# One-hot tables on GpSimd and a negated, pre-scaled query in a fused attention kernel

**Profile.** The page is one execution under the profiler, slowest core; times in us unless marked ns, Lnnn a source line. Parts: engine busy times, 40 slices in busy tenths (PEclk is TensorE's granted clock), DMA queues, the critical chain, the costliest instruction groups (busy, mean ns, idle before and its releaser), DMA issues. The chain is left out here.

```text
span 833.8 us, 17771 instructions
## 1 busy us (share of the span) xinstructions
PE 643.8 (77%) x6846; PEld 442.1 (53%) x6901; DVE 477.6 (57%) x1613; ACT 351.2 (42%) x973; POOL 151.3 (18%) x250
## 2 busy tenths in 40 slices
PE   4459896889968989698889536998893993598980
PEld 2236554665546746366566336787682593233350
DVE  1696845766657767568566332444437236335767
ACT  2535435464354654545544402333225135533345
POOL 1420006200053000350000061001335023011003
PEclk9659956989759998589899757999996597799995
DMA  8022020020200201002000162000131000003601
GB/s 283 0 78 77 2 78 1 3 78 2 78 1 2 78 2 52 28 2 79 2 3 3 42 207 85 2 26 17 27 84 51 0 2 0 0 1 78 127 1 51
DMA packets 23450, 36.10 MB, mean 43 GB/s; under 512 B 6724, under 2 KB 15048, under 8 KB 22344
## 3 DMA queue, kind: packets, MB, share of 16 engines
q1 hardware_dynamic: 21832, 32.73, 12.7%
q0 software_dynamic: 1536, 2.23, 0.9%
HBM read 29.54 MB, written 5.28 MB: 42 GB/s over the span
## 5 line engine op out<-in xcount | busy, mean ns | idle before, releaser
L689 ACT ACTIVATE P<-P,mx 128x256 f32<-128x256 f32 (+1 forms) x96 | 49.2, 513 | 141.0 <-DVE mx L882 141.0
L864 DVE TENSOR_TENSOR Gs<-bank,GT 128x512 f32<-128x512 f32 x96 | 66.1, 689 | 60.7 <-PE bank L450 56.4
L469 PE MATMUL bank<-KL,QT 128*128 128x128 f32 (+1 forms) x256 | 57.4, 312 | 15.0 <-ACT Vg L682 10.5
L450 PE MATMUL bank<-OH,KG 128*128 128x512 bf16 x155 | 49.2, 415 | 10.3 <-DVE mx L882 7.2
L469 PEld LDWEIGHTS bank<-KL,QT 128*128 128x128 f32 x256 | 45.8, 224 | 18.9 <-ACT Vg L682 6.4
L506 PE MATMUL bank<-C,P 128*128 128x128 f32 (+1 forms) x128 | 44.3, 346 | 7.5 <-ACT P L689 7.5
L500 PE MATMUL bank<-C,Gs 32*128 32x32 f32 x384 | 44.1, 237 | 3.3 <-ACT Vg L682 3.3
L678 ACT ACTIVATE PT<-bank 128x256 f32<-128x256 f32 (+1 forms) x128 | 44.2, 345 | 4.3 <-PE bank L508 3.2
L484 PE MATMUL bank<-Gs,QT 128*32 128x128 f32 x768 | 43.9, 303 | 0.0
L500 PEld LDWEIGHTS bank<-C,Gs 32*128 32x128 f32 x384 | 33.2, 146 | 17.9 <-issue 10.6
L877 DVE CUSTOM_DVE_ANT_0 P<-bank,C 128x256 f32<-128x256 f32 (+1 forms) x96 | 40.5, 422 | 3.2 <-PE bank L484 3.2
(11 more groups left out here) (348 smaller groups left out, 1630.8 us busy)
## 6 DMA issues: line engine op xcount, KB each, us to landing
BC<-idxd SPq DMA_DIRECT2D x8, 1536.0 KB, 6.3
GB<-gt_d SPq DMA_DIRECT2D x8, 512.0 KB, 14.1
W<-L_ffn_W SPq DMA_DIRECT2D x2, 1024.0 KB, 6.9
ys_d<-Ys SPq DMA_DIRECT2D x23, 64.0 KB, 1.5
xs_d<-zero SPq DMA_DIRECT2D x5, 256.0 KB, 7.2
XT<-x_features SPq DMA_DIRECT2D x4, 256.0 KB, 7.7
result<-X SPq DMA_DIRECT2D x4, 256.0 KB, 2.3
C<-shape_constants SPq DMA_DIRECT2D x1, 800.0 KB, 8.3
```

The costliest lines, as they stand in the source:

```text
L450: t = pe.matmul(bk[:, :], part, one, start=(n == 0), stop=(n == len(terms) - 1))
L469: t = pe.matmul(bk[:, 0:near], rows, m.KL[:, q, s0:s0 + near], start=True, stop=True)
L689: act.activation(Pk, Pk if far else bank[RING["score", k]][:, 0:width], ACT.Exp, scale=SCALE, bias=m.mx[:, k % SLOTS["P"], 1:2], accum_out ...
L864: v.tensor_tensor(m.Gs[:, f % SLOTS["Gs"], :].rearrange("p (t k) -> p t k", k=32), bank[RING["gather", k]][:, :].rearrange("p (t k) -> p t ...
```

**Starting point.**

| what | value |
| --- | --- |
| time, median of 3 runs | 832.88 us (832.78 to 835.7) |
| profiled execution: its time, its span | 835.57 us, 833.8 us |
| busy share of TensorE, VectorE, ScalarE, GpSimd | 77%, 57%, 42%, 18% |
| mean granted TensorE clock | 0.834 |
| tables OH on VectorE, whole kernel | 96, mean 363 ns, 34.8 us |
| exponentials of far steps | 96, mean 513 ns; ScalarE idle before them 141.0 us, released by the maximum (L882) |

**Computes.**

```python
_, idx = jax.lax.top_k(I, kk)                      # kk = 96, local keys forced in
key_c = (c_kv @ W_uk)[bi, idx].reshape(...)
value = (c_kv @ W_uv)[bi, idx].reshape(...)
kr_sel = (x @ W_kr)[bi, idx]
key_r = _pope(kr_sel, angles_k[None, None, :, :])
scores = (jnp.einsum('bhld,bhlkd->bhlk', q_c, k_c) + jnp.einsum('bhld,blkd->bhlk', q_r, key_r)) * scale
attn = jax.nn.softmax(scores.astype(jnp.float32), axis=-1)
out = jnp.einsum('bhlk,bhlkd->bhld', attn, v)
```

**Change tried.** The copies of the turned queries into QT multiply by -SCALE. The scores thus come out negated and scaled: masks are +1e30, the maximum becomes a minimum, which is itself the bias of the exponential, and the multiplication of the maximum by -SCALE is gone. The tables OH are made by GpSimd, at the start of turn k for step k+3, in six slots instead of three. The tables OH2 stay on VectorE, with a semaphore and three slots of their own.

```diff
-            act.activation(dst, filled()..., ACT.Copy).then_inc(s["prep_act"], 1)
+            act.activation(dst, filled()..., ACT.Copy, scale=-SCALE).then_inc(s["prep_act"], 1)
...
-        act.activation(Pk, ..., ACT.Exp, scale=SCALE, bias=m.mx[:, k % SLOTS["P"], 1:2],
+        act.activation(Pk, ..., ACT.Exp, scale=-1.0, bias=m.mx[:, k % SLOTS["P"], 0:1],
...
-SLOTS = {"OH": 3, "Gs": 4, "Vg": 5, "P": 4, "PT": 3}
+AHEAD_OH = 3
+SLOTS = {"OH": 6, "OH2": 3, "Gs": 4, "Vg": 5, "P": 4, "PT": 3}
...
 (sp_attention, before the load of BC for b)
             sp.wait_ge(s["oh"], FAR[STEP_OF[b - 2, 15]] + 1)
+            sp.wait_ge(s["oh2"], 4 * (b - 1))
...
 (pe_attention, gather)
         pe.wait_ge(s["oh"], f + 1)
+        if r >= 12:
+            pe.wait_ge(s["oh2"], 4 * b + r - 11)
...
 (dve_attention, one_hot)
-        t = v.tensor_scalar(m.OH[:, slot, :], at, c("iotap")[:, few:few + 1], None, ALU.is_equal)
-        if t0 >= 192:
-            few = 4 if t0 < 224 else 2
-            t = v.tensor_scalar(m.OH2[:, slot, :], at, c("iotap")[:, few:few + 1], None, ALU.is_equal)
-        t.then_inc(s["oh"], 1)
+        v.tensor_scalar(m.OH2[:, n % SLOTS["OH2"], :], m.BC[:, b % 2, (t0 - 64) * 32:(t0 - 64) * 32 + 512],
+                        c("iotap")[:, few:few + 1], None, ALU.is_equal).then_inc(s["oh2"], 1)
...
 (dve_attention, score)
-                                   scale=1.0, scalar=LOW, op0=ALU.add, op1=ALU.max, accum_out=mx[:, 0:1]).then_inc(dv.up(), 1)
+                                   scale=1.0, scalar=HIGH, op0=ALU.add, op1=ALU.min, accum_out=mx[:, 0:1]).then_inc(s["mx"], 1)
         else:
-            v.tensor_reduce(mx[:, 0:1], bk[:, 0:width], AX, ALU.max).then_inc(dv.up(), 1)
-        v.wait_ge(dv.sem, dv.n)
-        v.tensor_scalar(mx[:, 1:2], mx[:, 0:1], -SCALE, None, ALU.mult).then_inc(s["mx"], 1)
+            v.tensor_reduce(mx[:, 0:1], bk[:, 0:width], AX, ALU.min).then_inc(s["mx"], 1)
...
 (pool_attention)
+    def one_hot(k):
+        if k not in FAR:
+            return
+        b, r = STEPS[k]
+        f, t0 = FAR[k], 16 * r
+        few = 3 if t0 < 96 else 1 if t0 < 128 else 0
+        if r == 4:
+            g.wait_ge(s[f"g_b{b % 2}"], 16 * (b // 2 + 1))
+        if f >= SLOTS["OH"]:
+            g.wait_ge(s["gath"], f - SLOTS["OH"] + 1)
+        g.tensor_scalar(m.OH[:, f % SLOTS["OH"], :], m.BC[:, b % 2, (t0 - 64) * 32:(t0 - 64) * 32 + 512],
+                        m.c("iotap")[:, few:few + 1], None, ALU.is_equal).then_inc(s["oh"], 1)
...
     for k in range(TURNS):
+        if k + AHEAD_OH < NSTEP:
+            one_hot(k + AHEAD_OH)
         for p, x in PIECES[k]:
             piece(p, x)
```

More of the change, by code:

```diff
@@ L21 @@
 LOW = -3.0e38
+HIGH = 3.0e38
 class Tally:
@@ L82, in constants @@
                 m = np.concatenate([m, sf[None] > tok[:, None]], 1)
-            put(f"mask{t0 if t0 < 96 else r}", np.where(m, 0.0, -BIG))
+            put(f"mask{t0 if t0 < 96 else r}", np.where(m, 0.0, BIG))
     return np.ascontiguousarray(np.concatenate(cols, 1)), at
@@ L251, in attention_memory @@
     m.BC = sb("BC", [128, 2, 6144], BF16)
-    m.OH, m.OH2 = sb("OH", [128, SLOTS["OH"], 512], BF16), sb("OH2", [128, SLOTS["OH"], 512], BF16)
+    m.OH, m.OH2 = sb("OH", [128, SLOTS["OH"], 512], BF16), sb("OH2", [128, SLOTS["OH2"], 512], BF16)
     m.Gs, m.Vg = sb("Gs", [128, SLOTS["Gs"], 512]), sb("Vg", [128, SLOTS["Vg"], 4, 32])
@@ L432, in gather @@
         bk = bank[at]
-        hot, hot2 = m.OH[:, f % SLOTS["OH"], :], m.OH2[:, f % SLOTS["OH"], :]
+        hot, hot2 = m.OH[:, f % SLOTS["OH"], :], m.OH2[:, (4 * b + r) % SLOTS["OH2"], :]
         if t0 < 96:
@@ L647, in piece @@
             dst = m.QT[:, q, :].rearrange("p (g h t) -> p h g t", h=NH, t=4)[:, 4 * f:4 * f + 4, 32 * i:32 * i + 32, :]
-            act.activation(dst, filled()[:, :].rearrange("p (h g t) -> p h g t", h=4, t=4), ACT.Copy).then_inc(s["prep_act"], 1)
+            act.activation(dst, filled()[:, :].rearrange("p (h g t) -> p h g t", h=4, t=4), ACT.Copy, scale=-SCALE).then_inc(s["prep_act"], 1)
         elif what == "norm":
@@ L688, in score @@
         act.wait_ge(s["mx"], k + 1)
-        act.activation(Pk, Pk if far else bank[RING["score", k]][:, 0:width], ACT.Exp, scale=SCALE, bias=m.mx[:, k % SLOTS["P"], 1:2],
+        act.activation(Pk, Pk if far else bank[RING["score", k]][:, 0:width], ACT.Exp, scale=-1.0, bias=m.mx[:, k % SLOTS["P"], 0:1],
                        accum_out=m.SM[:, (k // 4) % 3, k % 4:k % 4 + 1]).then_inc(s["exp"], 1)
@@ L843, in one_hot @@
         b, r = STEPS[k]
-        if k not in FAR:
+        if r < 12:
             return
[L846 to L849, removed]
+        n, t0 = 4 * b + r - 12, 16 * r
+        few = 4 if t0 < 224 else 2
+        if r == 12:
             v.wait_ge(s[f"g_b{b % 2}"], 16 * (b // 2 + 1))
-        if f >= SLOTS["OH"]:
-            v.wait_ge(s["gath"], f - SLOTS["OH"] + 1)
-        t = v.tensor_scalar(m.OH[:, slot, :], at, c("iotap")[:, few:few + 1], None, ALU.is_equal)
-        if t0 >= 192:
-            few = 4 if t0 < 224 else 2
-            t = v.tensor_scalar(m.OH2[:, slot, :], at, c("iotap")[:, few:few + 1], None, ALU.is_equal)
-        t.then_inc(s["oh"], 1)
+        if n >= SLOTS["OH2"]:
+            v.wait_ge(s["gath"], FAR[STEP_OF[(n - SLOTS["OH2"]) // 4, 12 + (n - SLOTS["OH2"]) % 4]] + 1)
+        v.tensor_scalar(m.OH2[:, n % SLOTS["OH2"], :], m.BC[:, b % 2, (t0 - 64) * 32:(t0 - 64) * 32 + 512],
+                        c("iotap")[:, few:few + 1], None, ALU.is_equal).then_inc(s["oh2"], 1)
     def gathered(k):
@@ L2122 @@
 m_en m_t1 m_gx m_hea m_sm m_y m_gtt""".split()
-DVE_SEMS = """prep_dve dve angle rt logit oh gs mx os y st ln_st ln_sh ln_nv
+DVE_SEMS = """prep_dve dve angle rt logit oh2 gs mx os y st ln_st ln_sh ln_nv
 e_place e_xt e_ht w_v w_dve n_wg n_xp n_ga n_uv n_ev n_yv m_ct m_lt m_lg m_ge m_hg m_hev m_pr m_ot m_yb""".split()
-POOL_SEMS = """pool blank zero src kt rotg e_one w_pool n_set n_xb ln_gg m_we1""".split()
+POOL_SEMS = """pool blank oh zero src kt rotg e_one w_pool n_set n_xb ln_gg m_we1""".split()
 def program(nc, x, a, f0, a1, f1, const, out):
```

**Predicted.** The prediction took TensorE to be close to its limit in the attention, with VectorE partly setting its pace. From 833 us it took 19 us of returned waits and added 3 us for GpSimd: about 817 us, range 800 to 832 us.

**Outcome.** Faster: a run takes 3.3% less time than it did.

The kernel takes 810.16 us (median of 4 runs, 806.46 to 811.99) against 834.29 us for the kernel before (median of 4): the ratio is 0.9665, 95% interval 0.9624 to 0.9706: 24 us less by the medians, 28 us by the ratio. The profiled execution took 810.57 us, its span is 808.7 us.

The account below looks back on a forecast made before the run.

Parts of the forecast that it names:

- The step that a part of the queue's time comes back, sized by named waits: Attention: 60% of TensorE's 19.3 us of waits behind VectorE comes back, 11.6 us in 285 us, about 19 us overall.
- The step that a scaling costs 0.153 us: VectorE in the 285 us attention stretch: removing 79 scalings of the maximum takes 12.1 us off its work.
- The step that the clock only belongs to the lower end: TensorE in the attention: fewer waits may raise the granted clock, 0.93 or 0.80 before; counted only towards 800 us.
- The step that GpSimd costs 3 us: GpSimd's queue: rotations and tables delay each other and the first table waits for its load; charged 3 us.
- The price of a table: GpSimd in the attention: one table of 512 elements estimated at 0.8 to 1.5 us, fitting a step of about 3.2 us.
- The strongest way to the other side: Four preparations: slow or late GpSimd tables stall TensorE 3 to 5 us each; about 843 us; slower by over 0.5%: 0.10.

**Why the prediction was right in direction and range, and too small in its middle.**

The prediction was 817 us with a range of 800 to 832 us; the kernel took 810.16 us, ratio 0.9665, a gain of 24 us by the medians and 28 us by the ratio, where 16 us had been forecast. Direction and cause, VectorE's queue, were right; that the sum came out near is in part luck, since it scaled waits that turned out to hold little of the gain.

**The main cause of the measured gain** is that VectorE does its work in order, in the loop that sets the pace of the attention, and that both its queue and the handover from it to ScalarE and TensorE got shorter. The larger part is the scaling of the maximum, one instruction on 128x1 elements in each of 128 steps: with the scale moved into the queries alone the kernel took 819.08 us, ratio 0.9789. With a like instruction put back behind the release, so that only VectorE pays for it, the ratio was 0.9905; so some 10 us (give or take 5) of those 18 are VectorE's time, and the other 8 (give or take 3) are the earlier release of ScalarE and of the next gather.

The tables on GpSimd alone gave 0.9922, and on top of the moved scale some 10 us. Whether that is VectorE's time or the tables' readiness stays open. For VectorE's time speaks that an idle comparison of a table's size put back into each far step of VectorE cost 7.6 us (0.9756), although that comparison took 446 ns where a table had taken 363, and that tables made on VectorE three steps ahead gained nothing over the moved scale alone (0.9788 against 0.9789). For readiness speak the traces. In both of those kernels TensorE ran through the start of the far steps of sequence 1 at 2.4 GHz, and the way from the first to the fifth of them took 15.6 and 15.4 us, against 24.2 us before and 24.9 us with the scale moved alone. And the first rotated keys came at 55.65 us with the whole change, at 55.70 us with the load put back, but at 58.15 us before, at 58.30 us with the scale moved alone, and at 60.66 us with the tables three steps ahead on VectorE.

**The step that a part of the queue's time comes back, sized by named waits.** The prediction added three waits of TensorE behind VectorE, 19.3 us in a stretch of 285 us, took 60% of them and scaled that to the whole attention, 19 us. This is the mis-sized term: 24 to 28 us came. It erred in both directions. The largest of the three waits, 8.6 us behind ScalarE's value copy, did not shrink (10.4 us after); the two for the maximum shrank from 10.7 to 7.3 us, a third and not 60%. So the waits that the prediction summed account for little. What changed in every step is in no row of waits: VectorE's next work starts 0.19 us earlier (0.34 instead of 0.53 us from the minimum's start to the next instruction), and so does the exponential (0.46 instead of 0.65 us). 128 x 0.19 is 24 us, of which 18 came back with the scale moved alone.

**The step that a scaling costs 0.153 us.** By its busy time, 79 of them made 12.1 us. Its price in the queue was its wait for the maximum's end and its own issue, 0.19 us together, and it stood twice on the way: ahead of VectorE's next work, and ahead of what it releases. A sum by busy time sees the first too small and the second not at all.

**The step that the clock only belongs to the lower end.** The mechanism was right, and it belonged into the middle. In the kernel before, TensorE stood still for some 1.3 us at 104 us, for a table behind the top-k in VectorE's queue, and then ran at 1.2 GHz until 130 us; in the kernel after it ran on at 2.4 GHz, and the way from the first to the fifth far step took 15.4 instead of 24.2 us. Two useless matmuls put into that one standstill of the kernel before took it to 830.82 us, ratio 0.993, and kept the clock at 2.4 GHz from 106 to 118 us. What removed the standstill is the early table: with the scale moved alone it stayed (1.29 us, and again a clock of 0.50), and with the tables three steps ahead on VectorE it was gone. An early table does not always keep the clock: with the tables on GpSimd alone TensorE waited for none there, yet its clock was 0.50 from 106 us on, and that way took 20.0 us. Read in stretches of 3 us from 40 to 520 us, with a clock of 0.5 counted as wholly slow and one between in proportion, the kernel before spends 176 us at 1.2 GHz and the kernel after 144 us. This is not a gain of 32 us beside the others, since a stretch at the low clock costs only what TensorE had to do in it. Nor does it put the kernels in order: it is 166 us with the scale moved alone, 170 with the tables on GpSimd alone, but 138 with the whole change and VectorE's load put back, each in a single execution. How much of the whole gain went through the clock stays open.

**The step that GpSimd costs 3 us.** The price of a table was put too low, at 0.8 to 1.5 us; it took 1.59 us, 4.4 times VectorE's 0.363 us. The charge was nevertheless too high. TensorE's matmuls waited 2.7 us for the very first table and 0.3 us for all the others; the first one still came earlier than before, begun at 51.98 us instead of 55.04 us. The tables' 152 us lay in GpSimd's free time. They did slow VectorE: from 60 to 425 us, the products of two operands in the index sums went from 416 to 484 ns (18 of them) and the second tables from 374 to 408 ns (about 30 of them), together about 2 us. It is GpSimd's tables that do it: with the tables three steps ahead on VectorE these two are 416 and 376 ns, and where an idle comparison was put on VectorE beside GpSimd's tables, 510 and 492 ns. The Trainium skill (GPSIMD Engine Reference, Key points) has it that GpSimd shares its SBUF interfaces with VectorE and contends with VectorE's instructions that have two inputs in SBUF or run in a 2-port mode; the trace agrees for the products, which have two such inputs, and for the comparisons no run shows the mode. The strongest way to the other side, tables late by rotations, did not come: GpSimd waited 85 us for free slots between 60 and 450 us.

**What to carry to other kernels.**

In a software pipeline in which one in-order engine hands work to the others, price a small instruction by what stands behind it: from the end of the work before it to the start of the next on its own engine, and to the start of what it releases. Here an instruction of 0.15 us in each of 128 steps was worth 18 us, while the waits of TensorE for the maximum shrank by some 4 us in the whole change. And when a change shortens waits of TensorE, look in the stretches for places where a standstill is followed by half the granted clock: filling one standstill of some 1.3 us was worth about 6 us here (2 to 9).

**What the runs showed of the hardware.**

- A VectorE instruction that writes an accumulator lets an independent one start with its accumulator read (0.34 us after the start of the minimum, with the scale moved into the queries alone). An instruction that waits for its result starts 0.12 us after the start of that read, and one 128x1 instruction without a wait, recorded at 0.15 us, costs the queue only 0.06 us (0.40 instead of 0.34 us).
- GpSimd needs 1586 ns for a comparison of 512 bf16 elements a partition with a scalar, 3.1 ns an element, where VectorE needs 363 ns. The Trainium skill (GPSIMD Engine Reference, Engine selection), in its row on elementwise work, calls an operation with one input on GpSimd roughly line-rate; this comparison takes 4.4 times VectorE's time, and the measurement decides.
- While GpSimd makes such tables, a comparison of the same size takes VectorE 446 ns instead of 363 ns, and a product with two inputs of 128x192 f32 480 to 510 ns instead of 416 ns.
- Matmuls of no use keep the clock as useful ones do: 1.48 us of them in the right place kept the next 12 us at 2.4 GHz, where the clock had been 0.54 and 0.50, and shortened the kernel by some 6 us (2 to 9).
